# An output tile's norm applied behind its projection with a centred weight; TensorE and ScalarE staggered by two tiles in the last stage

## The edit

The norm's mean is removed from the weight: `Wo` (already scaled by `norm_w`) has its column means over the 256 input features subtracted, once, with a product by ones on TensorE and two VectorE instructions at chunk 6. The raw mixer tile is transposed and projected as soon as it is loaded, and the factor 1/sqrt(var) is applied in `gated`, which becomes one three-operand instruction; a factor sqrt(256) moves into the gate's eviction. ScalarE's `out_normed` and GpSimd's `shift` product are gone, VectorE's spread goes from seven instructions to four. Two tiles' transposes share one bank and one eviction. TensorE's order in a round becomes: turn back the previous gate, transposes of the previous two tiles, turn the new gate pair, experts two rounds ahead, two projections. ScalarE's round becomes norm, eviction, gate of the previous round, next moments, SiLU. The stage begins three pairs of steps earlier (35 pairs instead of 32), and the last two tiles have norm groups of their own.

```diff
+FIRST = WOVEN * NP - 3
+OUTS = T // 2 - FIRST
+LATE = OUTS - 2
-NORMS = tuple((q, q + 4) for q in range(0, NT - 4, 4)) + ((NT - 4, NT - 1), (NT - 1, NT))
+NORMS = tuple((q, q + 4) for q in range(0, NT - 4, 4)) + ((NT - 4, NT - 2), (NT - 2, NT - 1), (NT - 1, NT))
-        home_a = psT[1][:, 0:NP * HD].rearrange("p (n k) -> p n k", n=NP)
+        home_a = psB[1][:, 4 * HD + HD * HD:4 * HD + HD * HD + NP * HD].rearrange("p (n k) -> p n k", n=NP)
-        oTs = xTs
+        oTs = work[:, o5:o5 + 4 * D].rearrange("p (u h c t) -> p u h c t", u=2, h=2, c=KC)
+        def projected(n):
+            return psA[(n + 1) // 2 % 2 if n == NT - 1 else n // 2 % 2][:, n % 2 * D:(n % 2 + 1) * D]
...
             def out_scales(q):
-                pool.tensor_tensor(rstd[:, lo:hi], var[:, lo:hi], neghalf[:, lo:hi], ALU.pow).then_inc(s_fp, 1)
-                pool.wait_ge(s_fp, q + 1)
-                pool.tensor_tensor(shift[:, lo:hi], nmean[:, lo:hi], rstd[:, lo:hi], ALU.mult).then_inc(s_fr, hi - lo)
+                pool.tensor_tensor(rstd[:, lo:hi], var[:, lo:hi], neghalf[:, lo:hi], ALU.pow).then_inc(s_fr, hi - lo)
...
-            def out_normed(n):
-                act.wait_ge(s_fr, n + 1)
-                act.activation(f_on[:, n % FR, :], f_on[:, n % FR, :], ACT.Identity, bias=shift[:, n:n + 1],
-                               scale=rstd[:, n:n + 1]).then_inc(s_on, 1)
+            def out_turned(lo, hi):
+                k = lo // 2
+                act.wait_ge(s_oT, hi)
+                if k >= 2:
+                    act.wait_ge(s_s, 2 * k - 2)
+                act.activation(oTs[:, k % 2, lo % 2:lo % 2 + hi - lo, :, :],
+                               psT[1][:, lo % 2 * D:(lo % 2 + hi - lo) * D].rearrange("p (h c t) -> p h c t", c=KC, t=P),
+                               ACT.Copy).then_inc(s_oTs, hi - lo)
...
             for j in range(NT // 2):
                 normed(j)
-                if j % 2 == 1 and j // 2 + YR < NT // GM:
-                    act.wait_ge(s_yab, j + 1)
-                    load_y(j // 2 + YR)
+                if j > 0:
+                    out_turned(2 * j - 2, 2 * j)
+                    turned_back(j - 1)
                 if j + 1 < NT // 2:
                     moments(j + 1)
+                if j % 2 == 0 and j // 2 + YR < NT // GM:
+                    act.wait_ge(s_yab, j + 2)
+                    load_y(j // 2 + YR)
                 silu_g(j)
-                if j > 0:
-                    for n in (2 * j - 2, 2 * j - 1):
-                        out_normed(n)
-                        out_turned(n)
-                turned_back(j)
...
+            for c in range(KC):
+                mm = pe.matmul(psB[0][:, 0:D], ones[:, :], wo_sb[:, c, :], start=(c == 0), stop=(c == KC - 1))
+            mm.then_inc(s_ws, 1)
...
-            def out_rows(n):
-                pe.wait_ge(s_on, n + 1)
+            def out_turn(n):
+                pe.wait_ge(s_fl[n % SL], 16 * (n // SL + 1))
+                if n >= 2:
+                    pe.wait_ge(s_oTs, n if n == NT - 1 else n // 2 * 2)
...
+            def project_out(n):
                 pe.wait_ge(s_oTs, n + 1)
+                if n >= 4:
+                    pe.wait_ge(s_sgm, n - 1 if n == NT - 1 else n // 2 * 2 - 2)
...
-            add_experts(0)
+            pe.wait_ge(s_wc, KC)
+            for j in range(2):
+                add_experts(j)
             for j in range(NT // 2):
-                if j + 1 < NT // 2:
-                    add_experts(j + 1)
+                if j > 0:
+                    turn_back(j - 1)
+                    for n in (2 * j - 2, 2 * j - 1):
+                        out_turn(n)
                 turn_y(j)
-                turn_back(j)
+                if j + 2 < NT // 2:
+                    add_experts(j + 2)
                 if j > 0:
                     for n in (2 * j - 2, 2 * j - 1):
-                        out_rows(n)
+                        project_out(n)
+            turn_back(NT // 2 - 1)
...
             def gated(n):
-                dve.wait_ge(s_s, n + 1)
+                dve.wait_ge(s_s, min(n // 2 * 2 + 2, NT - 1) if n < NT - 1 else NT)
                 dve.wait_ge(s_g2, n + 1)
+                dve.wait_ge(s_fr, n + 1)
-                dve.tensor_tensor(f_sg[:, n % SL, :], psA[n % 2][:, 0:D], x_acc[:, n, 0:D], ALU.mult).then_inc(s_sgm, 1)
+                dve.scalar_tensor_tensor(out=f_sg[:, n % SL, :], in0=projected(n), scalar=rstd[:, n:n + 1],
+                                         in1=x_acc[:, n, 0:D], op0=ALU.mult, op1=ALU.mult).then_inc(s_sgm, 1)
+            def center_weight():
+                dve.wait_ge(s_ws, 1)
+                for c in range(KC):
+                    dve.scalar_tensor_tensor(out=wo_sb[:, c, :], in0=psB[0][:, 0:D], scalar=-1.0 / D, in1=wo_sb[:, c, :],
+                                             op0=ALU.mult, op1=ALU.add).then_inc(s_wc, 1)
```

More of the change, by code:

```diff
@@ L173, in build @@
                     for n in range(2))
+        o5 = (FR + 2 * SL) * D
+        oTs = work[:, o5:o5 + 4 * D].rearrange("p (u h c t) -> p u h c t", u=2, h=2, c=KC)
         s_x = [sem(f"s_x{n}") for n in range(len(STATS))]
@@ L256, in build @@
         s_fv = sem("s_fv")
-        s_fp = sem("s_fp")
         s_fr = sem("s_fr")
-        s_on = sem("s_on")
+        s_ws = sem("s_ws")
+        s_wc = sem("s_wc")
         s_oT = sem("s_oT")
@@ L419, in _ @@
                 fetch(n)
-            for s in range((NCH - WOVEN) * NP):
-                if s + 2 < NT - 1:
+            for s in range(OUTS):
+                if s + 2 < NT - 2:
                     fetch(s + 2)
+                if s + 2 == LATE:
+                    fetch(NT - 2)
                 if s >= LAG + 1:
                     store(s - LAG - 1)
-                if s + 2 >= LAG:
+                if LAG <= s + 2 < NT + LAG:
                     fetch_x(s + 2 - LAG)
-                if s % NP == GATED:
-                    c = WOVEN + s // NP - 1
+                if (FIRST + s) % NP == GATED:
+                    c = (FIRST + s) // NP - 1
                     sp.wait_ge(s_og, c + 1)
@@ L434, in _ @@
             fetch(NT - 1)
-            for n in range((NCH - WOVEN) * NP - LAG - 1, NT):
+            for n in range(OUTS - LAG - 1, NT):
                 store(n)
-                if n + 3 < NT:
+                if OUTS + 2 - LAG <= n + 3 < NT:
                     fetch_x(n + 3)
@@ L591, in _ @@
                 ready = LAND0 + landed // MH * LAND_STEP
-                if landed < NM * MH and (g - SHARED * NP) * PAIR_STEP + LAND0 >= ready or g >= WOVEN * NP - 1:
+                if landed < NM * MH and (g - SHARED * NP) * PAIR_STEP + LAND0 >= ready or g >= FIRST - 1:
                     while landed < NM * MH:
@@ L598, in _ @@
                         landed += 1
-                        if g < WOVEN * NP - 1:
+                        if g < FIRST - 1:
                             break
@@ L605, in _ @@
                     prepare_part(g // NP + 1, g % NP - 4)
-                s = g - WOVEN * NP
+                s = g - FIRST
                 if s >= 0:
                     for q, (lo, hi) in enumerate(NORMS):
-                        if s == hi:
+                        if s == (hi if hi < NT - 1 else LATE + 1) and hi < NT:
                             out_scales(q)
@@ L612, in _ @@
                         sum_up(s - LAG - 1)
-                    if s % 2 == 0:
+                    if s % 2 == 0 and s < NT:
                         spreads(s // 2)
-            for n in range((NCH - WOVEN) * NP - LAG - 1, NT):
+            for n in range(OUTS - LAG - 1, NT):
                 if n == NT - 1:
@@ L784, in turned_back @@
                 act.wait_ge(s_gB, j + 1)
-                act.activation(x_acc[:, 2 * j:2 * j + 2, 0:D], psB[0][:, :].rearrange("p (n d) -> p n d", n=2), ACT.Copy)\
-                    .then_inc(s_g2, 2)
-            def out_normed(n):
-                act.wait_ge(s_fr, n + 1)
-                act.activation(f_on[:, n % FR, :], f_on[:, n % FR, :], ACT.Identity, bias=shift[:, n:n + 1],
-                               scale=rstd[:, n:n + 1]).then_inc(s_on, 1)
[L793 to L798, removed]
+                act.activation(x_acc[:, 2 * j:2 * j + 2, 0:D], psB[0][:, :].rearrange("p (n d) -> p n d", n=2), ACT.Copy,
+                               scale=float(D) ** 0.5).then_inc(s_g2, 2)
+            def out_turned(lo, hi):
[6 more added lines that the diff above has]
+                               ACT.Copy).then_inc(s_oTs, hi - lo)
             for g in range(YR):
@@ L804, in _ @@
                 normed(j)
-                if j % 2 == 1 and j // 2 + YR < NT // GM:
-                    act.wait_ge(s_yab, j + 1)
-                    load_y(j // 2 + YR)
+                if j > 0:
+                    out_turned(2 * j - 2, 2 * j)
+                    turned_back(j - 1)
                 if j + 1 < NT // 2:
                     moments(j + 1)
+                if j % 2 == 0 and j // 2 + YR < NT // GM:
+                    act.wait_ge(s_yab, j + 2)
```

(94 more changed lines are left out.)

## What the kernel has to compute

```python
B, T, D, H, HD = 8, 512, 256, 16, 16        # x: (8, 512, 256)
xn = layernorm(x)
# mixer: q, k, v, decay, gamma from xn; a scan over the 512 time steps
S = S * exp(gk)[..., None]
S = S + k[..., None] * ((a @ S) + v)
o = q @ S                                    # per head
o = o * sigmoid(xn @ Wog1 @ Wog2)            # gated output
mu, var = mean(o), var(o)                    # over the 256 features of a token
s = ((o - mu) * rsqrt(var + 1e-5) * norm_w) @ Wo
# feed-forward: 8 experts, 2 per token, then a norm with gamma and beta
g = silu(layernorm(moe(xn)) * gamma + beta)
out = x + s * g
```

## Baseline

| what | value |
|---|---|
| median of 3 runs | 1235.33 us (1234.92 to 1239.51) |
| profiled execution | 1241.86 us, span 1240.1 us |
| busy share of the span: PE, DVE, ACT, POOL | 76%, 90%, 32%, 75% |
| 1060 to 1120 us: PE, DVE, ACT, POOL busy of 60 us | 41.46, 51.14, 32.27, 45.89 us |
| the same stretch: granted TensorE clock | 0.73 of full speed |
| 700 to 980 us: DVE busy of 280 us; clock | 262.60 us; 1.00 |

### One profiled run, no edit

One profiled execution on the slowest core, in us unless ns is written; L12 is line 12 of the kernel. 1 busy time (PEld: TensorE's weight loads), 2 busy tenths in 40 slices (PEclk: granted clock), 3 DMA queues, 4 the chain that ended last, 5 costly groups with the idle time before them and its releaser, 6 DMA issues.

```text
span 1240.1 us, 17339 instructions
## 1 busy us (share of the span) xinstructions
PE 941.8 (76%) x3773; PEld 686.6 (55%) x3774; DVE 1122.2 (90%) x3478; ACT 398.0 (32%) x1015; POOL 933.0 (75%) x926
## 2 busy tenths in 40 slices
PE   5888888200019999999999999999999952667663
PEld 2333333100017778888787878887888841445442
DVE  3789999999999999999999999899999999978882
ACT  3444544200003232233223333332332213454552
POOL 3766666447753888888888888888888888777763
PEclk9788989655559999999999999999999985676777
DMA  5565655464333566666566666666666453443322
GB/s 163 171 226 178 188 201 190 147 211 114 108 107 119 174 190 200 195 199 189 181 188 192 199 201 185 185 192 199 199 199 192 131 150 101 111 135 117 83 68 56
DMA packets 238034, 202.59 MB, mean 163 GB/s; under 512 B 140401, under 2 KB 216017, under 8 KB 237969
## 3 DMA queue, kind: packets, MB, share of 16 engines
q1 hardware_dynamic: 160930, 82.81, 25.5%
q10 hardware_dynamic: 70224, 100.49, 24.4%
q0 software_dynamic: 6816, 18.69, 4.5%
HBM read 139.42 MB, written 62.54 MB: 163 GB/s over the span
## 4 chain that ended last, share of the span: by engine, by line
PE 56%; DVE 17%; POOL 8%; DMA 7%; issue 6%; ACT 4%; SPq 3%; ACTq 0%; DVEq 0%; POOLq 0%
PE psF L899 22%; PE psA L887 20%; POOL xs_d L499 6%; PE psA L955 4%; PE psF L901 4%; DMA rec_d<-work 3%; PE psF L917 2%; DMA work<-xs_d 2%; DVE obh L1156 2%; SPq L337 2%; DVE ubuf L1172 1%; PE psT L875 1%; DVE prod_a L1167 1%; DVE work L1009 1%; PE psT L949 1%
## 5 line engine op out<-in xcount | busy, mean ns | idle before, releaser
L312 POOL TENSOR_TENSOR prod_a<-state,rbh 128x512 f32<-128x512 f32 x200 | 254.4, 1272 | 94.0 <-DVE state L1227 68.8
L899 PE MATMUL psF<-wts,work 128*128 128x256 f32 x1248 | 290.0, 386 | 2.3 <-ACT work L708 1.2
L887 PE MATMUL psA<-xT,wts 128*128 128x256 f32 x1248 | 281.9, 385 | 1.3 <-ACT xT L702 0.8
L887 PEld LDWEIGHTS psA<-xT,wts 128*128 128x128 f32 x1248 | 235.6, 191 | 45.0 <-issue 13.8
L899 PEld LDWEIGHTS psF<-wts,work 128*128 128x128 f32 x1248 | 232.3, 191 | 48.1 <-issue 16.8
L329 POOL TENSOR_TENSOR prod_q<-state,rbh 128x512 f32<-128x512 f32 x175 | 221.9, 1268 | 0.0
L1156 DVE TENSOR_REDUCE obh<-prod_q 128x16 f32<-128x272 f32 x512 | 218.7, 428 | 0.0
L708 ACT ACTIVATE work<-psA,b_sb 128x256 f32<-128x256 f32 x312 | 130.7, 470 | 162.4 <-PE psA L887 159.0
L1214 DVE TENSOR_REDUCE ubuf<-prod_a 128x16 f32<-128x272 f32 x200 | 86.1, 431 | 46.5 <-POOL prod_a L312 46.4
L719 ACT ACTIVATE work<-psF,work 128x256 f32<-128x256 f32 x78 | 36.9, 473 | 256.8 <-PE psF L901 245.7
L875 PE MATMUL psT<-ident,work 128*128 128x128 f32 x156 | 24.2, 279 | 118.2 <-DMA work<-xs_d 118.2
(11 more groups left out here) (171 smaller groups left out, 1564.0 us busy)
## 6 DMA issues: line engine op xcount, KB each, us to landing
wts<-in_L_ffn_W_dram ACTq DMA_DIRECT2D x78, 1024.0 KB, 5.4
rec_d<-work SPq DMA_DIRECT2D x32, 768.0 KB
rbh<-rec_d SPq DMA_DIRECT2D x32, 768.0 KB, 5.6
xs_d<-zero SPq DMA_DIRECT2D x26, 387.0 KB, 9.2
work<-xs_d ACTq DMA_DIRECT2D x39, 258.0 KB, 5.6
wts<-y_d ACTq DMA_DIRECT2D x16, 512.0 KB, 5.7
x_acc<-in_L_attn_x_dram SPq DMA_DIRECT2D x32, 128.0 KB
o_d<-obh SPq DMA_DIRECT2D x32, 128.0 KB, 7.3
```

Source lines behind the costliest of these rows:

```text
L312: eng.tensor_tensor(prod_a[:, n, 1:3, :, 0:HD], state[:, g % SR, :, :].unsqueeze(1).broadcast_to(wide), rows.unsqueeze(2).broadcast_to(wid ...
L887: mm = pe.matmul(psA[m // 2 % 2][:, m % 2 * MT:(m % 2 + 1) * MT], w1_sb[v][:, c, m * P:(m + 1) * P], xgT[:, c, :], start=(c == 0), stop=(c ...
L899: pe.matmul(psF[q][:, 0:D], hT[:, m, q * P:(q + 1) * P], w2_sb[v][:, m, :], start=(m == 0), stop=False)
```

## Forecast, written ahead of the run

The prediction took a ring between engines, not VectorE alone, to bound the last stage's scan. Gains of 18 us there and 6.5 us at the end, less 1 us for centring, made 23.5 us: near 1212 us, range 1200 to 1223.

## Timing with the edit

New time over old: 0.9825, so faster.

The changed kernel takes 1215.51 us (median of 4 runs, 1214.18 to 1216.52), against 1235.12 us before (1234.06 to 1239.51): 0.9825 of the time, 95% interval [0.9806, 0.9844]. (The two medians alone give 0.984, near the upper end of that interval; the interval itself stands for a gain of 19 to 24 us.) The forecast was 1212 us, 1200 to 1223. The profiled execution took 1215.06 us, that of before 1241.86 us, 6.7 us above its median; so the traces lie 26.8 us apart, the medians 19.6 us. What follows takes the two traces apart; their sums are larger than the gain of the medians.

The account below looks back on a forecast made before the run.

Parts of the forecast that it names:

- The ring as the bound: Last stage: engines waiting on each other bound the scan, not VectorE alone; VectorE waits 20.4 us for GpSimd's product.
- the norm as a link of it: Last stage: ScalarE's norm is among the serial steps between one pair's gate and the next pair's sums; two rounds take 23.88 us.
- The 18 us of gain in the scan: Last stage's scan: about 12 stalled rounds at 2.04 us, some 24 us, less a quarter, leave 18 us.
- a quarter of the 24 us: Last stage's scan: estimated share of VectorE's removed waiting that comes back as short waits.
- The 6.5 us at the end: Last tile, statistics to gate product: 10.17 us before; transposes start as the tile lands, leaving 3.27 us; removes 6.5 us.
- Centring the weight: Extra work on VectorE for the weight's centring: costs about 1 us.
- The sum: Whole kernel: 18 + 6.5 - 1 = 23.5 us gained, near 1212 us.
- The rival: Inside the scan: gate product stalls VectorE 1.2 us in each of 30 pairs (36 us), about 1248 us; slower 0.06.

## Afterwards

### Why the prediction was right, and where its terms were off

**The main cause.** In the last stage the scan was paced by a ring through TensorE and ScalarE: gate turned back, transposes, evictions and projections of two tiles, expert sums, moments, and then GpSimd's power behind them. The new order of work on TensorE and ScalarE opens that ring. VectorE's idle time in the last 35 pairs of the scan falls from 24.8 to 2.9 us, and that stretch from 187.8 to 169.55 us. With the two engines' orders put back, and the norm still behind the projection, the stretch took 188.6 us, and the kernel 0.9962 of the time before, against 0.9825 with the change. With the norm put back ahead of the transposes (which then follow the expert sums) and the new orders otherwise kept, the stretch took 171.9 us and the kernel 0.9857. So the order makes the gain in the scan, and the norm's new place hardly any. Two things in it were not tested by themselves. The run with the old orders also evicted each tile alone again: two evictions of 0.39 us in a round instead of one of 0.59 us, an estimated 0.2 us in each of 16 rounds. And TensorE's granted clock rose with the new order, which the last section takes up.

**The ring as the bound: right; the norm as a link of it: wrong.** The prediction read GpSimd's wait for ScalarE's moments as the cause and VectorE's wait for GpSimd's product as its price, about 24 us. Of the 21.8 us of that wait in the stretch 1.3 us are left. But the prediction also named ScalarE's norm among the serial steps between one pair's gate and the next pair's sums, and taking it off ScalarE as the first remedy. In the chain of waits before, the norm is no link of these rounds, and with the old orders two rounds of the ring took 23.68 us without the norm and 23.88 us with it.

**The 18 us of gain in the scan: right in size (18.25 us in the traces), wrong in what is given back.** The prediction took a quarter of the 24 us to return as short waits for GpSimd, as GpSimd's heavy steps and VectorE's spread (the small instructions that make the variances of a norm group of up to four tiles) would fall on different pairs. The waits left are 2.9 us in all. What came back is VectorE's own work, 3.7 us: three more gate products inside the scan (30 instead of 27), the product with three operands at 0.481 us instead of 0.418 us, and one more norm group. That the two sums come out alike, 6 us forecast and 2.9 + 3.7 = 6.6 us measured, is luck. And the spread, cut from seven instructions to four, got hardly shorter: its records, which overlap, sum to 26.6 us for 9 groups, against 26.0 us for 8 before. What costs is not the number of instructions but that they run beside GpSimd's scan products and are held up by them, a collision which the prediction left out. For the form after this was tested: with one operand of each such instruction in PSUM, in six instructions instead of four, VectorE was busy 17.4 us less and the kernel took 1203.52 us, 0.9706 of the time before.

The Trainium skill's page "SBUF — State Buffer", section "Who interferes with whom", states that a VectorE instruction with two inputs in SBUF contends with a GpSimd instruction that reads SBUF. The traces agree: 1.19 us for such an instruction beside a GpSimd product, 0.16 us for the form with one input in PSUM.

**The 6.5 us at the end: nearly right in size, one condition missed.** The prediction said that with the norm off the path the last tile's gate product would follow the start of its transposes by 3.27 us, where 10.17 us had passed from its statistics. The difference of the two is 6.9 us; the prediction put down 6.5. From the statistics to the gate product it measured 3.29 us, 6.88 us less than before. But the gate product now also needs the last power, and before the change that power came 4.2 us after its variance, since GpSimd took it behind two sums that waited for loads of the input. Taking the norm off the path doesn't cure this. With the stage started three pairs later, all else as changed, the power came 3.6 us after its variance, the last tile took 5.37 us, and the tail behind the scan was 23.2 us, not 20.0. With the norm put back ahead of the transposes, and the early start kept, the last tile took 6.09 us and the tail was 23.0 us. So the shorter tail needs both the norm's new place and the earlier start; the prediction counted the first alone. The tail is 8.0 us shorter in the traces (28.0 to 20.0); the other 1.1 us of this lie in the store of the scan's last outputs, 4.06 us before and 2.97 us after; with the later start it took 3.67 us. In the kernel's whole time the earlier start shows no gain (0.9824 without it, 0.9825 with it, each uncertain by 0.002 to 0.003), because the scan's stretch is 4.6 us longer with it.

**Centring the weight: right.** The two VectorE instructions that subtract the column means take 0.75 us, where 1 us was forecast.

**The sum.** 23.5 us were forecast; the medians give 19.6 us, the traces 26.8 us. Nearly all of the difference of the last two is the profiled execution of before, 6.7 us above its median. Which part of that execution was longer can't be read from one trace, so how the 19.6 us of the medians divide between scan and tail is known only roughly, from ratios: with the old orders put back 0.0038 of the time before was left of the gain (0.0017 to 0.0060, 2 to 7 us), the rest of 0.0175, some 17 us, went with the orders.

**The rival.** The prediction's way to a slower kernel was a stall of VectorE at the gate product, which now waits for both projections of its pair and for GpSimd's power. In the changed kernel no such wait shows inside the scan. It is real, though: with the old orders and the new gate product VectorE waited 27.7 us there for the projections. The new order has them ready in time.

### What to carry to other kernels

When engines wait for each other in a ring, find the ring in the chain of waits and reorder one round against the next; taking away an instruction that isn't in the chain (here 0.6 us of norm in each of 28 tiles) brought nothing to the scan. Then look again at what bounds: here VectorE was busy 98% of the stretch after the change, but about a tenth of that was small two-operand instructions held up by GpSimd. The profile counts this as busy; what gave it away was the same instruction's duration elsewhere (1.19 us against 0.16 us). And in a tail, check every input of the last product, also those which an in-order engine makes late because of work queued ahead of them.

### What the runs showed of the hardware

A two-operand instruction of 128x4 values on VectorE lasted until the GpSimd product beside it ended: 1.07 and 1.19 us, beside products of 1.26 and 1.27 us. The same instructions took 0.15 and 0.16 us while GpSimd was idle (in the kernel with the old orders put back, at 1083 us), and 0.15 to 0.17 us beside such a product with one operand in PSUM. Two more copies into PSUM, at 0.16 to 0.17 us each, made the step for a norm group faster, 0.95 us (1115.79 to 1116.74) instead of 2.49 us (1119.15 to 1121.64).

The mean granted clock of TensorE in the last 35 pairs of the scan was 0.70 before and 0.73 with the old orders put back; in the four traces with the new order it was 0.78 to 0.81. All lie between its levels of 1.2 and 2.4 GHz; in the tail behind the scan, after the change, where TensorE was busy 2.76 of 20 us, it was 0.50, the lower one. The low clock made the ring longer. The four matmuls of a tile's projection took 2.07 us in the tail before, at a granted clock of 0.50 (1228 to 1232 us), and 1.13 us at 1.00 (1212 to 1221 us); in the ring they mostly took 1.7 to 2.1 us. At the higher clock a round with two tiles would be up to 1.9 us shorter, about 10 us instead of 11.94 (an estimate from these rows), and VectorE's own work in a round is 163.0 / 17.5 = 9.3 us. By this estimate the low clock is a good part of why the ring set the pace. How much of the gain the higher clock makes was not tested.
